# A fused cross-attention and expert feed-forward kernel: weight splits, tile transposition and waits moved to other places in their queues

## Chip, cores and metric

The kernel runs on one core of one Trainium2 chip, as one launch. The metric is the device time in microseconds; of several runs the median is given. The profile is one further execution of the same program, recorded by the hardware profiler.

## What is computed

A batch of 16 sequences with 100 tokens of 256 channels passes through one decoder layer: cross-attention to a context of 361 tokens with 192 channels (16 heads of 64), then a feed-forward layer with one shared expert and seven switched ones, of which each token takes one.

```python
def xattn(x, y, Wq, Wkv, Wproj, bproj):
    q = (x @ Wq)...                      # 16 heads of 64
    k, v = (y @ Wkv)...
    atten = softmax(einsum('bhid,bhjd->bhij', q, k) * 64 ** -0.5)
    return einsum('bhij,bhjd->bhid', atten, v)... @ Wproj + bproj

def ffn(x):
    shared_out = swiglu(x, sw1, sw2, sw3)
    probs = sigmoid(clip(x @ router_w.T + routing_bias, -50.0, 50.0))
    topk_probs, topk_idx = top_k(probs, 1)
    switched = sum over e of where(topk_idx == e, p, 0) * swiglu(x, ew1[e], ew2[e], ew3[e])
    total_weight = clip(0.5 + p + 1e-8, 0.5, 2.0)
    return 0.5 / total_weight * shared_out + switched / total_weight

x = x + xattn(layernorm(x), ctx_768, ...)
x = x + ffn(layernorm(x))
```

All data are float32.

## The kernel before

Five engine queues are written by hand, each as one program, and they meet only at semaphores (`wait_ge`, `then_inc`). An instruction that waits holds all that stands behind it on its engine.

**Split operands.** Products that need more than the rounded format's accuracy are made of two parts. ScalarE or GpSimd rounds a matrix (`..._hi`), VectorE or GpSimd subtracts that from the original (`..._lo`), and TensorE adds three products (lo by hi, hi by lo, hi by hi) in PSUM. `w_rest` makes the low parts of the key and value weights, line 1300 those of the output weights (`wp_lo`, in three groups of 2, 2 and 4 pairs of heads), `rest_of_h` (L1358) those of the shared expert's hidden values, `split_up` those of a switched expert's first weights: half on VectorE (L1577, semaphore `rw_split`), half on GpSimd (L563, `rw_split_last`), with ScalarE's rounding ahead of both (L1130).

**Attention.** 128 steps, one for a batch and a pair of heads; eight steps make a batch. Step n holds on TensorE the scores of pair n (L697), in odd steps the values times probabilities of two pairs (L721), in even steps from 4 on the output projection of two pairs (L735), the transposition of the probabilities of step n − 1 (L751), and projections of keys and values for later steps (L606 to L625). In step 4 the key projection needs the last key columns (`w_split` at 6). VectorE's step n has `nmax` (L1255), `kT_lo` (L1228), a wait for ScalarE's exponentials, `rinv` (L1266), the copy of the transposed probabilities (L1277), in odd steps `o_lo` (L1281), and then what that step has besides: the key weights' last columns in step 3, `wp_lo` in steps 3, 5 and 7, statistics of x. GpSimd splits q of step n + 1, multiplies the probabilities by `rinv` (L515) and splits the next context batch `y_raw` (L473 to L481). SyncE issues, when the key columns are split, the load of the shared expert's weights, a fill of the row buffer `xs_dram` with zeros, and the load of `y_raw` of batch 2 (L404). The first and the last 16 steps or so are written out; those between are a loop.

**Shared expert.** Four chunks of four batches. A chunk has six `shared_up` blocks (L811), a silu on ScalarE, a multiplication on VectorE (L1352), the split of the hidden values, and `shared_down` (L854); `shared_acc` (L1481) adds to `x_sb`, and SyncE stores the chunk to `out` (`base_stored`).

**Switched experts.** Rows are sorted by expert through `xs_dram` with indirect DMAs, each expert's rows begin at a new tile of 128. There are at least NT_MIN = 13 and at most NT = 19 tiles; here there are 15, known only at run time. Tile t takes a transposition (L879) of tile t + 1, the first products (L904), silu and product (L1613), the down products of tile t − 1 (L915), and the transposition of the hidden values (L923). VectorE's `finish` scales the result into `y_out` (L1596, `idx_ready`) and makes the row numbers (L1598, `ry_ready`); GpSimd's `add_tile` adds the rows to `out` with an indirect DMA (L554, `y_added`). The low parts of even tiles lie over the buffer `xr`, those of odd tiles (`w_up_lo1`) over the first 2816 columns of `x_sb`, which are batches 0 to 10, and `w_up_hi1` over `xnT`. From tile 13 on GpSimd asks for each tile number whether it is in use (`pool.If`), splits, adds, and waits for that add. Experts 3 to 6 are loaded late, two and two (L429), among the tiles' own loads (L420).

Of the kernel before, what the change touches and what calls it, by code (L numbers as in the profile page):

```python
# [6 lines left out]
F32 = mybir.dt.float32  # L7
# [4 lines left out]
ALU = mybir.AluOpType  # L12
# [32 lines left out]
WP_STEP = (2, 4, 6)  # L45
# [15 lines left out]
CHB = 4  # L61
# [34 lines left out]
def build(nc, x, ylay, wq, wkv, wproj, bproj, eye, router, rbias, experts, consts, out):  # L96
    xs_dram = nc.dram_tensor("xs_dram", (NTX * T, XW), F32, kind="Internal").ap()
    with ExitStack() as ctx:
# [3 lines left out]
        def sem(name):  # L102
            return ctx.enter_context(nc.semaphore(name))
# [101 lines left out]
        with ExitStack() as first:  # L205
# [57 lines left out]

        x_hi_ready, x_split, gu_in_psum, silu_ready, h_raw_ready, h_hi_ready, h_ready, down_ready, xacc_ready, base_stored = (sem(n) for n in (
            "x_hi_ready", "x_split", "gu_in_psum", "silu_ready", "h_raw_ready", "h_hi_ready", "h_ready", "down_ready", "xacc_ready", "base_stored"))

# [25 lines left out]
        def past(t, n):  # L292

            return not isinstance(t, int) or t > n
# [15 lines left out]
        def more_chunks(c, ahead=1):  # L310

            return c + ahead < CHUNKS
# [17 lines left out]
        def static(it):  # L330
            return isinstance(it, int)
# [40 lines left out]
        def _(sp):  # L372
# [41 lines left out]
            def store_base(c):  # L414

                sp.wait_ge(xacc_ready, c * CHB + CHB)
                sp.dma_start(out.rearrange("b q c -> q b c")[:, bass.ds(c * CHB, CHB), :], x_sb[:, bass.ds(c * CHB, CHB), :]).then_inc(base_stored, 16)

# [44 lines left out]
        def _(pool):  # L463
# [105 lines left out]
            split_up(0)  # L569
            pool.wait_ge(base_stored, 16 * CHUNKS)  # L570
            split_up(1)
            for t in range(1, NT_MIN):
                split_up(t + 1)
                add_tile(t - 1)
            for i in range(2):
                pool.wait_ge(y_added[i], 16 * ((NT_MIN - i) // 2))
            for t in range(NT_MIN, NT + 1):
                if t < NT:
                    with pool.If(used > t):
                        split_up(t + 1)  # L580
                with pool.If(used > t - 1):
                    add_tile(t - 1)
                    pool.wait_ge(y_added[(t - 1) % 2], 16 * ((t - 1) // 2 + 1))

        @block.tensor
        def _(pe):
# [278 lines left out]
            def shared_chunk(c):  # L865
                if past(c, 0):
                    for m in range(1, IC):
                        shared_up(c, m)
                if more_chunks(c):
                    shared_up(c + 1, 0)  # L870
                shared_down(c)
                if not past(c, 0):
                    count_tokens()
# [8 lines left out]
            for c in range(CHUNKS):  # L882
                if not more_chunks(c):
                    transpose_tile(0, 0)
                shared_chunk(c)
# [5 lines left out]
            def routed(t, par, last=False):  # L891
# [14 lines left out]
                if past(t, 0):  # L906

                    e = expert_of(pe, t - 1)
                    wait_late(pe, e)
                    pe.wait_ge(rhT_ready, t)  # L910
                    if past(t, 1):
                        pe.wait_ge(ry_ready, t - 1)
                    for m in range(IC):
                        rows = 128 if m < IC - 1 else IR
                        mm = pe.matmul(ps[:, 5, 0:C], hT_rt[1 - par][:rows, m, :],  # L915
                                       w_ex[:rows, bass.ds(e, 1), CC * W13 + m * C:CC * W13 + (m + 1) * C].rearrange("p o n -> p (o n)"), start=m == 0, stop=m == IC - 1)
                    mm.then_inc(ry_in_psum, 1)
# [263 lines left out]
        def _(dve):  # L1181
# [67 lines left out]
            def step(it, u):  # L1249
# [10 lines left out]
                if static(it) and n == 2:  # L1260
                    w_rest(4, VALUE, V_COLS[1])
                if static(it) and it == B // 2 - 1:
                    meanwhile(u)
# [18 lines left out]
                if not (static(b) and b == 0):  # L1282
# [9 lines left out]
                    if g == 5:  # L1292
                        x1_variance(bo)
                if static(it) and n == 3:
                    w_rest(5, KEY, K_COLS[3])
                if static(it) and n - 1 in WP_STEP:

                    groups = WP_GROUPS[WP_STEP.index(n - 1)]
                    dve.wait_ge(wp_hi_ready, n // 2)
                    dve.tensor_tensor(wp_lo[:, groups], wp_raw[:, groups], wp_hi[:, groups].bitcast(F32), ALU.subtract).then_inc(wp_ready, 1)  # L1300
                if static(it) and it == 0 and u == 4:
# [254 lines left out]
            def shared_chunk(c):  # L1556
                rest_of_h(c, 0)
                for m in range(1, IC):
                    shared_h(c, m)
                if more_chunks(c):  # L1560
                    mult_h(c + 1, 0)
                for j in range(CHB):
                    shared_acc(c, j)
# [15 lines left out]
            shared_chunk(2)  # L1579
            tile_in_T(0, 0)  # L1580

# [18 lines left out]
            def routed(t, par, last=False):  # L1600
# [4 lines left out]
                if not past(t, 0):  # L1605
                    e = expert_of(dve, 0)
                    with dve.If(e > EARLY - 1):
                        split_up(0, e, 0)
                if past(t, 0):
                    split_up(t + 1, expert_of(dve, t + 1), 1 - par)  # L1610

# [52 lines left out]
```

## Time and profile before

| | |
|---|---|
| median of 3 runs | 819.7 us (818.82 to 819.85) |
| the profiled execution | 818.86 us |
| its span, first to last instruction | 817.1 us |
| granted TensorE clock, mean | 0.991 |
| busy: TensorE, VectorE, ScalarE, GpSimd | 786.6, 479.0, 419.6, 442.6 us |
| DMA | 40.48 MB, 50 GB/s in the mean |

Times in the views are microseconds from the start of the span. The ends of matmuls are modelled, so the bracket with TensorE's idle time can be a little shorter than the time by which it was late.

### The profile page before, as it was taken

How to read it: one execution, taken by the hardware profiler on the slowest of the kernel's cores; microseconds unless marked ns; L12 is line 12 of the kernel's file. 1: busy time of each engine (PE TensorE's matmuls, PEld its weight loads, DVE VectorE, ACT ScalarE, POOL GpSimd, SP SyncE). 2: the span in 40 equal slices, each digit the busy share in tenths (PEclk: the TensorE clock that was granted, in tenths of full speed). 3: DMA queues.
4: the chain of work that ended last, by engine and by line, in shares of the span. 5: the costliest groups of instructions: out<-in, count | busy, mean ns of one | idle time of the engine just before them, and what ended most of it. 6: DMA issues, size and time to landing. Idle time of an engine off the chain costs nothing.

```text
span 817.1 us, 17299 instructions
## 1 busy us (share of the span) xinstructions
PE 786.6 (96%) x6106; PEld 664.4 (81%) x6107; DVE 479.0 (59%) x1028; ACT 419.6 (51%) x1109; POOL 442.6 (54%) x533
## 2 busy tenths in 40 slices
PE   8899999999999999999999999999999997999994
PEld 6778888888888888888888888888889986888873
DVE  3677656656565665656566565567776444455552
ACT  5555555555555555555555555555654333455651
POOL 3566656565565656556565656655500711566663
PEclk9999999999999999999999999999999999999997
DMA  8370000000000000000000000000061314812211
GB/s 288 130 211 19 2 20 2 19 3 15 18 0 18 0 18 2 17 18 0 18 0 18 2 19 1 2 1 2 1 282 68 92 50 180 315 29 32 35 15 18
DMA packets 18800, 40.48 MB, mean 50 GB/s; under 512 B 2396, under 2 KB 14180, under 8 KB 17732
## 3 DMA queue, kind: packets, MB, share of 16 engines
q1 hardware_dynamic: 15428, 36.23, 13.0%
q0 software_dynamic: 3184, 3.30, 2.5%
q10 hardware_dynamic: 144, 0.37, 0.2%
q8 instruction: 27, 0.44, 0.2%
q14 instruction: 17, 0.14, 0.1%
HBM read 32.06 MB, written 8.16 MB: 49 GB/s over the span
## 4 chain that ended last, share of the span: by engine, by line
PE 88%; DVE 3%; issue 2%; ACT 2%; DMA 2%; POOL 2%; DVEq 0%; POOLq 0%; ACTq 0%
PE ps L619 11%; PE ps L751 11%; PE ps L606 10%; PE ps L721 9%; PE ps L697 8%; PE ps L904 7%; PE ps L735 6%; PE ps L591 6%; PE ps L854 5%; PE ps L915 4%; PE ps L625 4%; PE ps L811 4%; PE ps L611 1%; PE ps L923 1%; DMA out<-y_out,idx 1%
## 5 line engine op out<-in xcount | busy, mean ns | idle before, releaser
L515 POOL TENSOR_TENSOR probs<-probs,rinv 100x722 f32<-100x722 f32 x128 | 178.4, 1393 | 197.5 <-DVE rinv L1266 197.4
L1255 DVE TENSOR_REDUCE nmax<-ps 100x2 f32<-100x722 f32 x128 | 116.3, 909 | 116.8 <-PE ps L697 116.5
L999 ACT ACTIVATE probs<-ps,nmax 100x361 f32<-100x361 f32 x256 | 141.5, 559 | 66.2 <-DVE nmax L1255 66.2
L965 ACT ACTIVATE v_sb<-ps 121x512 f32<-121x512 f32 x96 | 57.3, 598 | 163.4 <-PE ps L625 163.4
L751 PE MATMUL ps<-ident,probs 100*121 100x100 f32 x768 | 106.4, 275 | 0.0
L751 PEld LDWEIGHTS ps<-ident,probs 100*121 100x121 f32 x768 | 95.3, 186 | 7.9
L1277 DVE COPY pT<-ps 121x600 f32<-121x600 f32 x128 | 98.3, 768 | 2.5 <-PE ps L751 2.3
L563 POOL TENSOR_TENSOR w_up_lo<-w_ex,w_up_hi 128x1408 fp32r<-128x1408 f32 x16 | 53.5, 3342 | 55.9 <-DMA out<-x_sb 27.1
L721 PEld LDWEIGHTS ps<-pT,v_sb 121*64 121x64 f32 x1536 | 67.6, 137 | 16.6 <-issue 15.9
L721 PE MATMUL ps<-pT,v_sb 121*64 121x100 f32 x1536 | 80.0, 253 | 0.4 <-ACT v_sb L965 0.3
L1266 DVE RECIPROCAL rinv<-rsum 100x2 f32<-100x2 f32 x128 | 21.3, 166 | 98.9 <-ACT probs L999 98.5
L949 ACT ACTIVATE kT_hi<-ps 128x362 fp32r<-128x362 f32 x128 | 60.0, 469 | 33.7 <-PE ps L611 33.7
L1228 DVE TENSOR_TENSOR kT_lo<-ps,kT_hi 128x362 fp32r<-128x362 f32 x128 | 67.0, 524 | 1.0 <-ACT kT_hi L949 1.0
L500 POOL TENSOR_TENSOR q_hi<-q_raw,one 128x100 fp32r<-128x100 f32 x128 | 47.0, 367 | 24.5 <-ACT q_raw L955 18.2
L697 PE MATMUL ps<-kT_hi,q_lo 64*100 64x362 f32 x256 | 55.7, 336 | 1.5 <-ACT probs L999 0.7
L502 POOL TENSOR_TENSOR q_lo<-q_raw,q_hi 128x100 fp32r<-128x100 f32 x128 | 51.0, 398 | 10.0
L591 PE MATMUL ps<-xnT,wq_sb 128*128 (+1 forms) x256 | 54.0, 336 | 1.6 <-ACT xnT L989 1.6
L611 PE MATMUL ps<-yb_ll,w_hi 64*128 64x362 f32 x128 | 54.6, 430 | 0.0
L697 PE MATMUL ps<-kT_lo,q_hi 64*100 64x362 f32 x256 | 52.8, 324 | 0.0
L697 PE MATMUL ps<-kT_hi,q_hi 64*100 64x362 f32 x256 | 52.5, 320 | 0.0
L999 ACT ACTIVATION_READ_ACCUMULATOR probs<-ps,nmax 100x1 f32 x256 | 50.4, 197 | 0.0
L625 PE MATMUL ps<-w_hi,yb_ll 64*121 64x512 f32 x96 | 46.6, 490 | 0.0
(182 smaller groups left out, 1904.7 us busy)
## 6 DMA issues: line engine op xcount, KB each, us to landing
w_ex<-experts SPq DMA_DIRECT2D x7, 2176.0 KB, 13.8
y_raw<-ylay SPq DMA_DIRECT2D x15, 364.0 KB, 3.1
xs_dram<-zeros SPq DMA_DIRECT2D x1, 2838.0 KB, 19.6
w_sh<-experts SPq DMA_DIRECT2D x1, 2176.0 KB, 9.3
xs<-xs_dram SPq DMA_DIRECT2D x16, 129.0 KB, 2.1
out<-x_sb SPq DMA_DIRECT2D x4, 400.0 KB
w_sh<-wkv SPq DMA_DIRECT2D x3, 512.0 KB, 8.2
x_sb<-x SPq DMA_DIRECT2D x3, 400.0 KB
```

The costliest lines, as they stand in the source:

```text
L515: pool.tensor_tensor(probs[:, buf, :, 0:LKV], probs[:, buf, :, 0:LKV], rinv[:, buf, :].unsqueeze(2).broadcast_to([LQ, 2, LKV]), ALU.mult). ...
L591: last = pe.matmul(acc, wq_sb[:, k, cols], xnT[:, k, bass.ds(it * TWO, TWO)], start=k == 0, stop=k == CC - 1)
L606: pe.matmul(acc[:, 0:LKE], w[:, KEY, a, cols], y[:, par, 0:LKE], start=i == 0, stop=False)
L619: pe.matmul(acc[:KT, :], y[:, par, rows], w[:, VALUE, a, cols], start=m == 0, stop=False)
L625: pe.matmul(acc[:KT, :], yb_ll[half_of_rows, par, rows], w_hi[half_of_rows, VALUE, 1, cols], start=False, stop=True).then_inc(v_in_psum, 1)
L697: last = pe.matmul(ps_s[:LQ, h, 0:LKE], qq[rows, buf, :], kk[rows, buf, :], start=m == 0, stop=m == 2)
L721: last = pe.matmul(ps_o[64 * h:64 * h + 64, i * LQ:(i + 1) * LQ], v_sb[:, j, cols], pT[:, i, j, h, :], start=j == 0, stop=j == NKT - 1)
L751: last = pe.transpose(ps_t[:KT, h, j * LQ:(j + 1) * LQ], probs[:, 1 - buf, h, j * KT:(j + 1) * KT], ident[:LQ, :LQ])
L999: last = act.activation(probs[:, buf, h, 0:LKV], ps_s[:LQ, h, 0:LKV], ACT.Exp, bias=nmax[:, buf, h:h + 1], scale=1.0, accum_out=rsum[:, bu ...
L1228: dve.tensor_tensor(kT_lo[:, g % 2, :], acc[:, 0:LKE], kT_hi[:, g % 2, :].bitcast(F32), ALU.subtract).then_inc(kq_lo_ready, 1)
L1255: dve.tensor_reduce(nmax[:, buf, :], ps_s[:LQ, :, 0:LKV], AX.X, ALU.max, negate=True).then_inc(nmax_ready, 1)
L1277: dve.tensor_copy(pT[:, 1 - buf, :, :, :].rearrange("p j h q -> p h j q"), ps_t[:KT, :, 0:NKT * LQ].rearrange("p h (j q) -> p h j q", j=NK ...
```

## The change

Seven edits, without a change in what is computed:

1. VectorE, steps 3, 5 and 7: the part of `wp_lo` stands ahead of the wait for the exponentials. The last key columns' `w_rest` goes from the end of step 3 to the same place of step 4.
2. TensorE: the transposition of tile 0 stands between the first products of the last shared chunk and its down products, not ahead of the chunk. VectorE's `tile_in_T(0, 0)` stands behind the chunk's last `rest_of_h`.
3. The last chunk's store has its own semaphore, `last_stored`. GpSimd splits tile 1's weights when the other three are stored, and waits for `last_stored` ahead of the first add.
4. VectorE, tile 0: `split_up` of tile 1 stands behind `tile_in_T(1)`, ahead of the wait for the silu, and waits for three stores, not four.
5. TensorE: the down products wait for `idx_ready` of the tile before, not for `ry_ready`.
6. GpSimd: the wait for all adds up to tile 11 goes. Behind an add stands the wait for the add before it.
7. GpSimd: a third test per tile number, `used == t`, holds the wait for the very last add.

```diff
@@ sync: store_base
-                sp.dma_start(out...).then_inc(base_stored, 16)
+                sp.dma_start(out...).then_inc(base_stored if more_chunks(c) else last_stored, 16)
@@ gpsimd
             split_up(0)
-            pool.wait_ge(base_stored, 16 * CHUNKS)
+            pool.wait_ge(base_stored, 16 * (CHUNKS - 1))
             split_up(1)
+            pool.wait_ge(last_stored, 16)
             for t in range(1, NT_MIN):
                 split_up(t + 1)
                 add_tile(t - 1)
-            for i in range(2):
-                pool.wait_ge(y_added[i], 16 * ((NT_MIN - i) // 2))
+
+            def wait_added(t):
+                pool.wait_ge(y_added[t % 2], 16 * (t // 2 + 1))
+
             for t in range(NT_MIN, NT + 1):
                 if t < NT:
                     with pool.If(used > t):
                         split_up(t + 1)
                 with pool.If(used > t - 1):
                     add_tile(t - 1)
-                    pool.wait_ge(y_added[(t - 1) % 2], 16 * ((t - 1) // 2 + 1))
+                    wait_added(t - 2)
+                with pool.If(used == t):
+                    wait_added(t - 1)
@@ tensor: shared_chunk
                 if more_chunks(c):
                     shared_up(c + 1, 0)
+                else:
+                    transpose_tile(0, 0)
                 shared_down(c)
...
             for c in range(CHUNKS):
-                if not more_chunks(c):
-                    transpose_tile(0, 0)
                 shared_chunk(c)
@@ tensor: routed
                     if past(t, 1):
-                        pe.wait_ge(ry_ready, t - 1)
+                        pe.wait_ge(idx_ready, t - 1)
@@ vector: step
                 if static(it) and n == 2:
                     w_rest(4, VALUE, V_COLS[1])
+                if static(it) and n - 1 in WP_STEP:
+                    groups = WP_GROUPS[WP_STEP.index(n - 1)]
+                    dve.wait_ge(wp_hi_ready, n // 2)
+                    dve.tensor_tensor(wp_lo[:, groups], ...).then_inc(wp_ready, 1)
+                if static(it) and n == 4:
+                    w_rest(5, KEY, K_COLS[3])
...
-                if static(it) and n == 3:
-                    w_rest(5, KEY, K_COLS[3])
-                if static(it) and n - 1 in WP_STEP:
-                    groups = WP_GROUPS[WP_STEP.index(n - 1)]
-                    dve.wait_ge(wp_hi_ready, n // 2)
-                    dve.tensor_tensor(wp_lo[:, groups], ...).then_inc(wp_ready, 1)
@@ vector: shared_chunk
                 if more_chunks(c):
                     mult_h(c + 1, 0)
+                else:
+                    tile_in_T(0, 0)
...
             shared_chunk(2)
-            tile_in_T(0, 0)
@@ vector: routed
-                if past(t, 0):
-                    split_up(t + 1, expert_of(dve, t + 1), 1 - par)
+                e = expert_of(dve, t + 1)
+                if not past(t, 0):
+                    dve.wait_ge(base_stored, 16 * (CHUNKS - 1))
+                split_up(t + 1, e, 1 - par)
...
                 if past(t, 0):
                     finish(t, par)
-                else:
-                    dve.wait_ge(base_stored, 16 * CHUNKS)
-                    split_up(1, expert_of(dve, 1), 1)
```

## Rows read from the trace of the kernel before

**Rows 1.** The page's first part: busy time, share of the span, instructions.

```profile
PE 786.6 (96%) x6106; PEld 664.4 (81%) x6107; DVE 479.0 (59%) x1028; ACT 419.6 (51%) x1109; POOL 442.6 (54%) x533
```

**Rows 2.** Timeline of TensorE, steps 4 to 8: start, duration, instruction, [idle before].

```profile
36.37 0.33 PE L735 MATMUL ps<-wp_hi,o_lo 128*100 128x256 f32 x1 [3.08 <-DVE wp_lo L1300]
...
41.31 0.38 PE L697 MATMUL ps<-kT_hi,q_lo 64*100 64x362 f32 x2
...
46.55 0.33 PE L735 MATMUL ps<-wp_hi,o_lo 128*100 128x256 f32 x1
...
49.90 0.39 PE L697 MATMUL ps<-kT_hi,q_lo 64*100 64x362 f32 x2
...
56.18 0.33 PE L735 MATMUL ps<-wp_hi,o_lo 128*100 128x256 f32 x1 [1.69 <-DVE wp_lo L1300]
```

**Rows 3.** Timeline of VectorE, steps 3 and 7.

```profile
35.53 0.69 DVE L1300 TENSOR_TENSOR wp_lo<-wp_raw,wp_hi 128x512 fp32r<-128x512 f32 x1
...
51.98 0.52 DVE L1228 TENSOR_TENSOR kT_lo<-ps,kT_hi 128x362 fp32r<-128x362 f32 x1
53.32 0.17 DVE L1266 RECIPROCAL rinv<-rsum 100x2 f32<-100x2 f32 x1 [0.82 <-ACT probs L999]
...
54.08 0.36 DVE L1281 TENSOR_TENSOR o_lo<-ps,o_hi 128x200 fp32r<-128x200 f32 x1
54.36 1.68 DVE L1300 TENSOR_TENSOR wp_lo<-wp_raw,wp_hi 128x1024 fp32r<-128x1024 f32 x1
```

**Rows 4.** Stretches: length, busy time of five engines, granted clock, DMA.

```profile
38.00:40.50 2.50, 2.50 (x8) 2.09 (x8) 1.96 (x7) 0.28 (x2) 1.47 (x2) 0.50 1.00 425
```

**Rows 5.** Timeline of GpSimd, steps 7 and 8.

```profile
53.57 1.39 POOL L515 TENSOR_TENSOR probs<-probs,rinv 100x722 f32<-100x722 f32 x1 [1.64 <-DVE rinv L1266]
...
59.71 0.79 POOL L473 TENSOR_TENSOR ya_hi<-y_raw,one 128x364 fp32r<-128x364 f32 x1
```

**Rows 6.** The tile y_raw, first 110 us: issues and landings.

```profile
L404 SPq DMA_DIRECT2D y_raw<-ylay x3: 333/747/11180, 36.7 to 75.2; - x3
...
DMA to landing us min/median/max: 3.1/9.2/19.6
```

**Rows 7.** Timeline of TensorE from the last shared chunk on.

```profile
666.32 0.63 PE L811 MATMUL ps<-x_hi,w_lo 128*128 128x400 f32 x2 [0.34 <-DVE hT L1352]
...
692.89 1.19 PE L904 MATMUL ps<-w_up_lo,xsT_hi 128*128 128x512 f32 x2 [1.88 <-DVE w_up_lo L1577]
...
701.85 0.38 PE L879 MATMUL ps<-ident,xs 128*128 128x128 f32 x2
...
709.47 0.38 PE L879 MATMUL ps<-ident,xs 128*128 128x128 f32 x2
...
794.62 0.50 PE L904 MATMUL ps<-w_up_lo,xsT_hi 128*128 128x512 f32 x1 [0.51 <-POOL w_up_lo L563]
...
803.47 3.05 PE L915 MATMUL ps<-w_ex,hT 128*128 x12 [1.39 <-DVE idx L1598]
```

**Rows 8.** DMA issues, 684 to 693 us: KB each, us to landing.

```profile
xs<-xs_dram SPq DMA_DIRECT2D x1, 129.0 KB, 13.4
```

**Rows 9.** Timeline of GpSimd, switched experts.

```profile
688.10 3.16 POOL L563 TENSOR_TENSOR w_up_lo<-w_ex,w_up_hi 128x1408 fp32r<-128x1408 f32 x1 [27.10 <-DMA out<-x_sb]
...
804.00 1.55 POOL L554 DMA_INDIRECT out<-y_out,idx  x1 [0.81 <-DVE idx L1598]
809.25 1.56 POOL L554 DMA_INDIRECT out<-y_out,idx  x1 [3.70 <-issue]
```

**Rows 10.** Timeline of VectorE, the last tile.

```profile
807.23 0.16 DVE L1598 SCALAR_TENSOR_TENSOR idx<-meta,idx_f 128x1 uint32<-128x1 f32 x1
```

**Rows 11.** Timeline of ScalarE, the last tile.

```profile
802.71 0.26 ACT L1153 ACTIVATE hT<-ps 64x128 f32<-64x128 f32 x1
```

**Rows 12.** Instructions of GpSimd's queue behind the last add, by line.

```profile
L581 POOLq COMPARE_BRANCH  x5: 41/45/50, 813.0 to 814.1; - x5
...
L98 POOLq DRAIN  x1: 2607/2607/2607, 814.2 to 814.2; - x1
```

More of the change, by code:

```diff
@@ L262, in build @@
             "xr_meta", "xr_ready", "xs_written"))
-        x_hi_ready, x_split, gu_in_psum, silu_ready, h_raw_ready, h_hi_ready, h_ready, down_ready, xacc_ready, base_stored = (sem(n) for n in (
-            "x_hi_ready", "x_split", "gu_in_psum", "silu_ready", "h_raw_ready", "h_hi_ready", "h_ready", "down_ready", "xacc_ready", "base_stored"))
+        x_hi_ready, x_split, gu_in_psum, silu_ready, h_raw_ready, h_hi_ready, h_ready, down_ready, xacc_ready, base_stored, last_stored = (sem(n) for n in (
+            "x_hi_ready", "x_split", "gu_in_psum", "silu_ready", "h_raw_ready", "h_hi_ready", "h_ready", "down_ready", "xacc_ready", "base_stored", "last_stored"))
         xsT_in_psum, xsT_ready, rgu_in_psum, rsilu_ready, rh_ready, rhT_in_psum, rhT_ready, ry_in_psum, idx_ready, ry_ready = (sem(n) for n in (
@@ L416, in store_base @@
                 sp.wait_ge(xacc_ready, c * CHB + CHB)
-                sp.dma_start(out.rearrange("b q c -> q b c")[:, bass.ds(c * CHB, CHB), :], x_sb[:, bass.ds(c * CHB, CHB), :]).then_inc(base_stored, 16)
+                sp.dma_start(out.rearrange("b q c -> q b c")[:, bass.ds(c * CHB, CHB), :], x_sb[:, bass.ds(c * CHB, CHB), :]).then_inc(base_stored if more_chunks(c) else last_stored, 16)
             def load_tile(t, par):
@@ L1261, in step @@
                     w_rest(4, VALUE, V_COLS[1])
+                if static(it) and n - 1 in WP_STEP:
+                    groups = WP_GROUPS[WP_STEP.index(n - 1)]
+                    dve.wait_ge(wp_hi_ready, n // 2)
+                    dve.tensor_tensor(wp_lo[:, groups], wp_raw[:, groups], wp_hi[:, groups].bitcast(F32), ALU.subtract).then_inc(wp_ready, 1)
+                if static(it) and n == 4:
+                    w_rest(5, KEY, K_COLS[3])
                 if static(it) and it == B // 2 - 1:
@@ L1293, in step @@
                         x1_variance(bo)
-                if static(it) and n == 3:
-                    w_rest(5, KEY, K_COLS[3])
-                if static(it) and n - 1 in WP_STEP:
-                    groups = WP_GROUPS[WP_STEP.index(n - 1)]
-                    dve.wait_ge(wp_hi_ready, n // 2)
-                    dve.tensor_tensor(wp_lo[:, groups], wp_raw[:, groups], wp_hi[:, groups].bitcast(F32), ALU.subtract).then_inc(wp_ready, 1)
                 if static(it) and it == 0 and u == 4:
```

## The prediction

> **What bounds the kernel now.** I read four views. The page first: TensorE is busy for 786.6 of 817.1 us [rows 1]. A microsecond of work saved elsewhere is worth nothing; one in which TensorE stood still is worth itself, if nothing next in line is late. So the next view is TensorE's timeline, and in it the idle times in brackets. Between 60 and 640 us there are none. They sit in two places: the first eight head-pair steps, and everything behind the last shared chunk. The change touches both and leaves the loop of the steps as it is.
>
> In the first place TensorE stands 3.08 and then 1.69 us, both times for `wp_lo` [rows 2]. VectorE's timeline of the same steps says why: in step 3 the split of the last key columns and then `wp_lo` are queued behind `o_lo`, so `wp_lo` is done at 36.22; in step 7 it starts at 54.36 [rows 3]. The clock went with it: at 38 to 40.5 us the granted clock is 0.50, which is the lower level of 1.2 GHz, after 3.08 us of idle TensorE [rows 4]. After 1.69 us it did not fall. In the second place TensorE waits 1.88 us for tile 1's `w_up_lo`, again followed by slow products, and at the end it is late at 794.62 and at 803.47 [rows 7].
>
> **The first steps.** In step 3, `wp_lo` moves ahead of the wait for the exponentials. Its input was rounded long before, its 0.69 us fit the 0.82 us in which VectorE waits there in every step [rows 3], and the key columns' split, 0.9 us and bound by ScalarE's rounding, leaves the path to the projection: TensorE needs it only in step 4, behind the projection, a transposition and a value product. It still ends at 35.5, since `wp_lo` begins at 35.53 right behind it [rows 3]. Without the wait the projection starts at 33.3, and TensorE comes to the first product that needs those columns 2.3 us later, at 35.6 to 35.7. The new cover is just long enough; that is 0 to 0.1 us lost. Gain of the idle time: 3.08 us.
>
> Then the clock. From projection to next scores is 46.55 to 49.90, 3.35 us, at full clock, and 36.37 to 41.31, 4.94 us, behind the stall [rows 2]. The difference of 1.59 us comes back if the stall goes. Together 4.67 us; with the slow clock kept, 3.08.
>
> Step 5 moves too. TensorE did not wait there, so I count nothing; a `wp_lo` of 0.69 us lies in the same 0.82 us.
>
> Step 7: `kT_lo` ends at 52.50 and `rinv` starts at 53.32. The double-sized `wp_lo` does not fit. Where it stands today it takes 1.68 us, but it starts at 54.36 inside GpSimd's multiplication of the probabilities, 53.57 to 54.96 [rows 3, 5], and ends 1.08 us behind that one's end. In the new slot GpSimd has yet to receive `rinv`, so I take 1.1 us: `wp_lo` ends at 53.6, and `rinv` is late by 0.28. `o_lo` started 0.76 behind `rinv` and took 0.36, so `o_lo` is ready at 54.72, and the product follows 0.14 behind as it does today (56.04 to 56.18): 54.86 in place of 56.18. Gain 1.32. If it takes the full 1.68 us, `rinv` comes at 54.18 and the gain is 0.74; 1.69 is all there is. A page speaks against these slots: the Trainium skill, "SBUF — State Buffer", section "SBUF: two separate sides", has VectorE and GpSimd share a port pair as "an exclusive lock, not a bandwidth split", so a split that meets GpSimd's split of q would push it or be pushed by a whole instruction. The 1.68 us in place of 1.1 agree with it, and by that rule step 3's `rinv` would be some 0.2 us late, which the 0.8 us between `o_lo` and the projection absorb; the sum would be the same.
>
> What is late next: TensorE is now 6 us ahead, while one thing keeps its absolute time. The loads of the shared weights, the zero fill and then `y_raw` of batch 2 start when the key split is done, at 35.5 as before. That `y_raw` load is issued at 36.7 and lands 19.6 us later, at 56.3 [rows 6]. GpSimd asks for it behind the probabilities of step 8, at 59.71 today with nothing to wait for [rows 5], now at 53.7. It will stand some 2.6 us; queued behind it are the q split of step 10 and the probabilities of step 9. TensorE asks for the first at about 58.7, and copy and split need 1.6 us, so a landing up to 57.1 costs nothing. Margin 0.8 us: I count zero.
>
> **The last shared chunk.** `tile_in_T(0)` and the transposition of tile 0 go behind the last gate products. VectorE's short copies no longer stand ahead of the multiplication for which TensorE waited 0.34 us at 666.32 [rows 7]; the two transposing matmuls (0.38 us) fall into a later wait for `h_lo`. Between 0.34 and 0.72; I take 0.6. The load of tile 2 on SyncE waits for that copy too, so it is issued some 12 us later, ahead of the last store; it is needed at 690 and such loads take a few us.
>
> **The second routed tile.** GpSimd waits 27.10 us for the last chunk's store before it splits tile 1's weights at 688.10 [rows 9], and VectorE does its half behind the h products. With three stores asked for, both splits run up to 10 us sooner. On VectorE it goes between `tile_in_T(1)` and the wait for the silu, over 3 us of idle queue for a split of 1.6, so the h products are not pushed. GpSimd's 3.16 us lie under the down products. TensorE loses the 1.88 us wait and, if the clock then holds, the slow products: from 692.89 to tile 3's transposition at 701.85 is 8.96 us, the whole next period only 7.62 (701.85 to 709.47) [rows 7]. That is 1.34 at least, 3.2 together, and TensorE would come to tile 3 at 698.6. But tile 3's rows are loaded behind two expert loads of 2176 KB: issued at about 686.1, landed 13.4 us later, at 699.5 [rows 8]. TensorE will stand there until 699.6. Gain 701.85 − 699.6 = 2.25 us. Bounds: 1.25 if the load lands a microsecond later, 3.2 if it does not hold TensorE. If the clock still falls, TensorE reaches tile 3 at about 699.9, and little changes.
>
> **The end.** GpSimd splits tile 14's weights only when an add has landed; TensorE is late for them at 794.62, by 0.51 us on idle time alone [rows 7]; I take 0.6. The last down product waits for VectorE's `idx` [rows 7]; `idx_ready` is given one instruction sooner, so what is left is ScalarE's copy, done at 802.97 [rows 11], and 0.14 us: 803.1, not 803.47, 0.37. The last add: its `idx` is ready at 807.39 [rows 10] and an add starts 0.81 us behind that, as at 804.00 [rows 9], so 808.20 would do, but it started at 809.25, behind the wait for the add before: 1.05. In all 2.02. Against it stands one more test per tile number: four more false ones behind the last landing. Seven such tests lie between 813.0 and 814.1 [rows 12], 0.16 us each: 0.6. The drain of 2.61 us behind them I leave as it is; if it ends at a set time after the last add, the 0.6 vanish. Gain 1.42, from 0.5 (a drain that grows) to 2.02.
>
> Replacing `ry_ready` by `idx_ready` inside the loop is worth nothing: no wait there.
>
> **Sum.** 4.67 + 1.32 + 0.6 + 2.25 + 1.42 = 10.3 us. Lows: 3.08 + 0.74 + 0.34 + 1.25 + 0.5 = 5.9. Highs: 4.67 + 1.69 + 0.72 + 3.2 + 2.02 = 12.3. The profiled execution took 818.86 us, span 817.1; 10.3 less is 808.6. The median of the runs is 0.84 higher, 819.7, so I say 809.4.
>
> **Rivals.**
> A, the clock still falls in the first steps: for it, GpSimd and VectorE chains are tight there, so TensorE keeps small gaps; against it, with no stall of 3 us the row at 1.69 us kept the full clock. 1.59 us less: 811.0.
> B, the end keeps its time: a longer drain or dearer tests eat the 1.42 us. Nothing in the trace tells the drain's cause. 810.8.
> C, tile 3's load does not hold TensorE: 1 us more, 808.4. For it: the load lands late only because expert loads are ahead, and their order on 16 engines may shift. Against it: nothing in their issue changes.
> D, slower: the `y_raw` load behind the zero fill holds GpSimd, then q and TensorE. From a landing at 57.1 on, each microsecond costs one. To be no faster, it would have to land at 67.4, 11 us later than it did; the same load with a quiet queue lands in 3.1 us [rows 6]. Time if it lands at 69: 821.
>
> **Chances.** The forecast, all terms inside their bounds: 0.62. A 0.10, B 0.11, C 0.08, D 0.03, the rest, a cause that I don't see, 0.06. A change under 0.2% (1.6 us) could not be told from none. Faster: 0.95; within 0.2%: 0.02; slower: 0.03. The range takes in A, B, C and two shortfalls at once, 807.4 to 812.4.
>
> **What would show it.** TensorE's waits without `wp_lo` at step 4 and with at most 0.5 us at step 8; granted clock 1.00 from 30 to 45 us; GpSimd idle some 2.6 us before `ya_hi` of batch 2 on a DMA; no wait at tile 1's `w_up_lo`, but one of about 1 us at tile 3's transposition (`issue` or DMA); adds of the last tiles not followed by idle GpSimd; last tests 0.6 us longer. I am wrong if the first products behind step 4 are still slow, if `ya_hi` passes its wait on to TensorE, or if the end has a new wait on GpSimd.

## The result and the profile after

The changed kernel takes 808.03 us (median of 4 runs, 807.67 to 808.3) where the kernel before takes 819.61 us (4 runs beside it, 818.82 to 819.85). The ratio is 0.9856, 95% interval 0.9843 to 0.9869: faster by 11.6 us, where 10.3 us were forecast. The profiled execution took 807.67 us, its span is 805.9 us against 817.1 us, so 11.2 us are to be found in the trace. The other 0.4 us are how the two profiled executions lie in their medians.

The page first, to be read against [rows 1]. TensorE did the same work, and its busy time is only 2.1 us less: 9.1 of the 11.2 us were idle time of TensorE, the rest mostly products at the lower clock.

```profile
PE 784.5 (97%) x6106; PEld 663.3 (82%) x6107; DVE 475.1 (59%) x1028; ACT 420.0 (52%) x1109; POOL 441.8 (55%) x533
```

TensorE's timeline in the first steps of the changed kernel answers to [rows 2] (start, duration, instruction, idle time before it in brackets):

```profile
9.30 0.54 PE L655 MATMUL ps<-ident,hT 100*128 100x100 f32 x4 [0.40 <-DVE hT L1214]
...
32.63 0.36 PE L740 MATMUL ps<-wp_hi,o_lo 128*100 128x256 f32 x1
...
36.10 0.39 PE L702 MATMUL ps<-kT_hi,q_lo 64*100 64x362 f32 x2
...
49.52 0.36 PE L740 MATMUL ps<-wp_hi,o_lo 128*100 128x256 f32 x1 [0.32 <-DVE o_lo L1293]
```

The 3.08 us in front of the projection of step 4 are gone. The scores of step 5 begin 5.21 us earlier (41.31 to 36.10), but 0.60 us of this was there already at the scores of step 4 (32.59 to 31.99), and 0.59 at the first transposition (9.89 to 9.30), ahead of every edit. The first load of x landed sooner: VectorE's statistics of it start at 5.33 (second line) and started at 5.92. TensorE in the kernel before, and then VectorE in the changed one:

```profile
9.89 0.54 PE L650 MATMUL ps<-ident,hT 100*128 100x100 f32 x4 [1.19 <-DVE hT L1209]
```

```profile
5.33 0.75 DVE L1197 BATCH_NORM_STATS2 stats<-x_sb 100x6 f32<-100x256 f32 x2 [4.44 <-DMA x_sb<-x]
```

So 4.61 us belong to the edits of steps 3 and 4. The projection of step 8 comes 6.66 us earlier (56.18 to 49.52), 1.45 us more, and waits 0.32 us instead of 1.69.

The granted clock in the stretches from 33 to 40 us, against 0.50 in [rows 4] (length, busy time of the five engines, granted clock, DMA share and GB/s):

```profile
33.00:36.00 3.00, 3.00 (x21) 2.41 (x21) 2.77 (x7) 2.10 (x7) 1.18 (x3) 1.00 0.20 41
36.00:40.00 4.00, 4.00 (x45) 3.42 (x45) 3.71 (x11) 2.90 (x8) 3.27 (x5) 1.00 0.92 337
```

VectorE in steps 3 and 7 answers to [rows 3]:

```profile
29.13 0.68 DVE L1271 TENSOR_TENSOR wp_lo<-wp_raw,wp_hi 128x512 fp32r<-128x512 f32 x1
30.04 0.17 DVE L1278 RECIPROCAL rinv<-rsum 100x2 f32<-100x2 f32 x1 [0.22 <-ACT probs L1004]
...
47.22 1.21 DVE L1271 TENSOR_TENSOR wp_lo<-wp_raw,wp_hi 128x1024 fp32r<-128x1024 f32 x1
48.36 0.15 DVE L1278 RECIPROCAL rinv<-rsum 100x2 f32<-100x2 f32 x1
```

In step 3 `wp_lo` fills the wait for the exponentials, and 0.22 us of that wait are left. In step 7 `wp_lo` takes 1.21 us (1.68 before), `rinv` follows without a gap, and that is the 0.32 us wait of TensorE.

GpSimd answers to [rows 5, 9]; its own `q_lo` of step 4 met `wp_lo`:

```profile
29.18 0.89 POOL L502 TENSOR_TENSOR q_lo<-q_raw,q_hi 128x100 fp32r<-128x100 f32 x1
...
33.23 0.40 POOL L502 TENSOR_TENSOR q_lo<-q_raw,q_hi 128x100 fp32r<-128x100 f32 x1
...
55.79 0.79 POOL L473 TENSOR_TENSOR ya_hi<-y_raw,one 128x364 fp32r<-128x364 f32 x1 [2.61 <-DMA y_raw<-ylay]
...
671.33 3.22 POOL L563 TENSOR_TENSOR w_up_lo<-w_ex,w_up_hi 128x1408 fp32r<-128x1408 f32 x1 [17.00 <-ACT w_up_hi L1135]
...
792.68 1.55 POOL L554 DMA_INDIRECT out<-y_out,idx  x1 [1.33 <-DVE idx L1604]
797.58 1.56 POOL L554 DMA_INDIRECT out<-y_out,idx  x1 [3.34 <-DVE idx L1604]
```

GpSimd's wait for `y_raw` is 2.61 us, in no row of TensorE. The split of tile 1's weights now waits for ScalarE's rounding and not for a store, and starts 16.8 us sooner. The last add waits for its indices and not for the add before it.

TensorE from the last shared chunk on, to be read against [rows 7]:

```profile
667.61 0.36 PE L859 MATMUL ps<-w_hi,h_lo 64*100 64x256 f32 x1 [1.07 <-DVE h_lo L1363]
...
676.21 0.42 PE L886 MATMUL ps<-ident,xs 128*128 128x128 f32 x2 [0.63 <-issue]
676.38 0.72 PE L909 MATMUL ps<-w_up_lo,xsT_hi 128*128 128x512 f32 x2
...
682.45 1.12 PE L928 MATMUL ps<-ident,hT 128*128 128x128 f32 x6 [1.99 <-DVE hT L1622]
...
683.65 1.20 PE L909 MATMUL ps<-w_up_lo,xsT_hi 128*128 128x512 f32 x2
...
692.39 0.38 PE L886 MATMUL ps<-ident,xs 128*128 128x128 f32 x2
...
792.87 3.05 PE L920 MATMUL ps<-w_ex,hT 128*128 x12 [1.05 <-ACT hT L1158]
```

Tile 1's products at 683.65 wait for nothing. But they are slow: 1.20 us where later ones of the same shape take 0.71. The granted clock fell behind the 1.99 us in which TensorE waits for the first tile's `hT`:

```profile
682.00:683.00 1.00, 0.55 (x5) 0.55 (x6) 0.40 (x2) 0.00 (x0) 0.00 (x0) 0.97 0.99 418
683.00:686.00 3.00, 3.00 (x11) 2.47 (x10) 0.99 (x4) 2.39 (x4) 0.00 (x0) 0.50 1.02 435
```

And tile 3's transposition, at 692.39, stands behind no wait.

GpSimd's queue at the end, against [rows 12]:

```profile
L98 POOLq DRAIN  x1: 2607/2607/2607, 803.0 to 803.0; - x1
```

The 11.2 us, place by place: 0.60 head; 4.61 first steps; 1.45 from there to step 8; 0.78 last shared chunk; 2.02 second routed tile (tile 3 9.46 us earlier, 701.85 to 692.39); 1.74 at the end. The chunk's part is read at the transposition of tile 1, which starts 7.44 us earlier than in the kernel before (683.65 to 676.21), with 6.66 us brought along:

```profile
683.65 0.41 PE L879 MATMUL ps<-ident,xs 128*128 128x128 f32 x2 [0.63 <-issue]
```

### The profile page after: what moved, and what is told of

The parts are those of the page before. It is cut to its first block, busy times and chain, and to the rows that moved or that the text cites. A ratio compares the mean times of both kernels' runs of the same rounds, so it can differ in the third digit from the quotient of the medians.

```text
span 805.9 us, 17307 instructions
## 1 busy us (share of the span) xinstructions
PE 784.5 (97%) x6106; PEld 663.3 (82%) x6107; DVE 475.1 (59%) x1028; ACT 420.0 (52%) x1109; POOL 441.8 (55%) x533
## 4 chain that ended last, share of the span: by engine, by line
PE 91%; issue 2%; DVE 2%; ACT 2%; POOL 1%; DMA 1%; ACTq 0%; POOLq 0%; DVEq 0%
PE ps L624 11%; PE ps L756 11%; PE ps L611 10%; PE ps L726 9%; PE ps L702 8%; PE ps L909 7%; PE ps L740 6%; PE ps L596 6%; PE ps L920 5%; PE ps L816 5%; PE ps L859 5%; PE ps L630 4%; PE ps L928 2%; PE ps L616 1%; PE ps L680 1%
```

## The experiments

The kernel before ran beside each group: 819.2 us for e1 to e4, 818.64 for e5 to e8, 819.64 for e9 to e12. Where two kernels of different groups are told apart by less than a microsecond, it is by the rows of their traces, which stand beside the medians.

**One edit of the first steps at a time.** To the kernel before, only the last key columns' split moved to step 4 (`e1_key_only`); then only `wp_lo` moved ahead of the exponentials (`e2_wp_only`).

```diff
 # e1
-                if static(it) and n == 3:
-                    w_rest(5, KEY, K_COLS[3])
...
+                if static(it) and n == 4:
+                    w_rest(5, KEY, K_COLS[3])
```

```diff
 # e2
                 if static(it) and n == 2:
                     w_rest(4, VALUE, V_COLS[1])
+                if static(it) and n - 1 in WP_STEP:
+                    groups = WP_GROUPS[WP_STEP.index(n - 1)]
+                    dve.wait_ge(wp_hi_ready, n // 2)
+                    dve.tensor_tensor(wp_lo[:, groups], wp_raw[:, groups], wp_hi[:, groups].bitcast(F32), ALU.subtract).then_inc(wp_ready, 1)
...
-                if static(it) and n - 1 in WP_STEP:
...
```

> The kernel before with one move alone: the last key columns' split goes from the end of step 3 to step 4; wp_lo stays where it was. Theory 1, the key split was what kept wp_lo late: behind o_lo it is then done at 32.6, ahead of the 33.3 at which TensorE asks for it. No wait at step 4, full clock behind it, 4.6 us gained; the 1.7 us of step 7 stay: about 815.0 us. Theory 2, it is wp_lo's own place that counts: wp_lo is still late in step 4 and less than 1 us is gained: 818.8.

Measured: 814.42 us (813.97 to 815.92), ratio 0.9941 (0.9925 to 0.9958) to the kernel before, which took 819.2 us on that chip. Theory 1 holds.

> The kernel before with wp_lo ahead of the wait for the exponentials in steps 3, 5 and 7, but the last key columns' split left at the end of step 3. Theory 1: no wait at step 4, but the split holds VectorE until 35.5, so the maximum of step 4 is 2.2 us late and TensorE waits about 1.1 us for the exponentials at the scores of step 5; step 7 gains 1.4. In all 4.67 - 1.1 + 1.4 = 5.0 us: 814.7. Theory 2, wp_lo alone makes the whole gain of the first steps: 6.1 us, 813.6, with no wait at step 5.

Measured: 814.33 us (814.18 to 815.08), ratio 0.9939 (0.9922 to 0.9955). Theory 1 holds in size, but not in place. TensorE's waits of the first of the two kernels, and then of the second:

```profile
41.82 0.33 PE L735 MATMUL ps<-wp_hi,o_lo 128*100 128x256 f32 x1 [0.22 <-DVE wp_lo L1300]
...
51.32 0.33 PE L735 MATMUL ps<-wp_hi,o_lo 128*100 128x256 f32 x1 [1.56 <-DVE wp_lo L1300]
```

```profile
36.60 0.40 PE L606 MATMUL ps<-ya_hi,w_hi 128*128 128x362 f32 x1 [1.41 <-DVE kT_lo L1228]
...
51.11 0.36 PE L735 MATMUL ps<-wp_hi,o_lo 128*100 128x256 f32 x1 [0.31 <-DVE o_lo L1286]
```

Either edit alone frees the projection of step 4 and keeps the clock at 1.00. Alone, the key split's move leaves the 1.56 us at step 8 (and puts 0.22 at step 6). Alone, `wp_lo`'s move leaves the key split where it holds VectorE: `kT_lo` of step 4, queued behind it, is late, and TensorE waits 1.41 us for it at the key projection of that step, not at the scores where I had put it. So the two edits overlap. They give 4.8 and 4.9 us alone and 6.1 together (4.61 + 1.45 in the traces), since 3.1 us of stall and the clock's 1.5 can be freed once only.

**The second routed tile alone** (`e3_second_tile`): the kernel before with the store's own semaphore and both halves of the split early.

```diff
 # pool
-            pool.wait_ge(base_stored, 16 * CHUNKS)
+            pool.wait_ge(base_stored, 16 * (CHUNKS - 1))
             split_up(1)
+            pool.wait_ge(last_stored, 16)
 # vector, each_tile
+                e = expert_of(dve, t + 1)
+                if not past(t, 0):
+                    dve.wait_ge(base_stored, 16 * (CHUNKS - 1))
+                split_up(t + 1, e, 1 - par)
```

> The kernel before with edits 3 and 4 alone (three stores in place of four, VectorE's split of tile 1 ahead of the silu). Theory 1, the clock falls behind the 2.0 us wait for the h products of tile 0 by itself: the wait for w_up_lo goes, tile 1's products are still slow at the start, TensorE reaches tile 3's transposition without a wait: 2.0 us gained, 817.7. Theory 2, the load of tile 3's rows holds TensorE: clock 1.00 at tile 1, then a wait of about 1.2 us ahead of tile 3: 2.25 us gained, 817.4, but with another trace.

Measured: 817.32 us (815.88 to 818.16, 7 runs), ratio 0.9972 (0.9961 to 0.9984). The two theories are 0.3 us apart and the runs spread over 2.3 us, so the times don't choose between them. The profiled execution is theory 2, with the clock at 1.00 at the second tile:

```profile
683.18 0.41 PE L880 MATMUL ps<-ident,xs 128*128 128x128 f32 x2 [0.62 <-issue]
...
689.40 0.87 PE L924 MATMUL ps<-ident,hT 128*128 128x128 f32 x6 [1.99 <-DVE hT L1617]
690.11 0.38 PE L880 MATMUL ps<-ident,xs 128*128 128x128 f32 x2
...
697.05 0.87 PE L924 MATMUL ps<-ident,hT 128*128 128x128 f32 x6
699.15 0.44 PE L880 MATMUL ps<-ident,xs 128*128 128x128 f32 x2 [1.23 <-DMA xs<-xs_dram]
```

The same 1.99 us of idle TensorE, and here no slow product behind it; instead TensorE is at tile 3 too soon and stands 1.23 us for its rows. From tile 1's transposition to tile 3's are 15.97 us, 2.23 less than before (683.65 to 701.85), where the forecast had 2.25. The changed kernel's profiled execution went the other way. Two covers lie over the same time, and which one shows differs; the arrival at tile 3 hardly does.

**The end alone** (`e4_tail`): the kernel before with the last adds' waits one tile later and `idx_ready` for `ry_ready`.

```diff
                 with pool.If(used > t - 1):
                     add_tile(t - 1)
-                    pool.wait_ge(y_added[(t - 1) % 2], 16 * ((t - 1) // 2 + 1))
+                    wait_added(t - 2)
+                with pool.If(used == t):
+                    wait_added(t - 1)
```

> The kernel before with edits 5, 6 and 7 alone (idx_ready, waits one tile later, a third test). Theory 1: the last add starts 2.2 us sooner, the tests behind its landing take 0.5 us longer, the drain keeps its 2.61 us: 1.7 us gained, 817.9. Theory 2, what is gained ahead of the last add is eaten by tests and drain: under 0.5 us, 819.2.

Measured: 817.63 us (816.56 to 818.56, 10 runs), ratio 0.9981 (0.9971 to 0.9991). Theory 1 holds: the last adds go at 801.49 and 806.39 where they went at 804.00 and 809.25 [rows 9], and the drain takes its 2.607 us again. Of the last add's 2.86 us, 0.65 were brought along (in this execution tile 3's transposition, far ahead of the last tiles, stands at 701.20 and not at 701.85), so 2.21 are of the end, as in the changed kernel.

```profile
801.49 1.55 POOL L554 DMA_INDIRECT out<-y_out,idx  x1 [1.33 <-DVE idx L1602]
806.39 1.56 POOL L554 DMA_INDIRECT out<-y_out,idx  x1 [3.34 <-DVE idx L1602]
```

**Clock or load at the second tile.** On top of the changed kernel: eight unused products in the first tile's 2.0 us wait, so that TensorE isn't idle (`e5_fill`); the same with tile 3's rows loaded ahead of the two late expert loads (`e6_fill_early`); the early load alone (`e11_early`). The filler's results go to a bank that nothing reads.

```diff
 # e5: tensor, each_tile
+                if not past(t, 0):
+                    for i in range(8):
+                        pe.matmul(ps[:, 7, 0:512], xsT_hi[:, 0, 0, :], w_up_hi[0][:, 0:512], start=True, stop=True)
 # e11: sync (e6 has both)
-            load_late(EARLY, EARLY + 2)
             load_next(2, 0)
+            load_late(EARLY, EARLY + 2)
```

> The changed kernel with eight products more on TensorE, into an unused bank, in the 2.0 us in which it waits for the h products of tile 0 (they take 1.9 us and nothing reads them). Theory 1, the clock fell because of that wait, and behind it lies the load of tile 3's rows: granted clock 1.00 at tile 1, TensorE comes 1.1 us sooner to tile 3's transposition, and finds its rows landing only 0.3 us or less ahead of its old time: it waits there some 0.8 us and the time falls by 0 to 0.3 us, 807.8. Theory 2, the load does not hold it: 1.1 us gained, 806.9. Theory 3, the clock falls for another cause: still slow products at tile 1, 808.0.

> As the kernel with eight products more, and the load of tile 3's rows issued ahead of the two late expert loads, not behind them. Theory 1: now neither clock nor load holds TensorE: 1.1 us gained against the changed kernel, 806.9. Theory 2, the load never held it: the same time as with the eight products alone.

> The changed kernel with the third tile's rows loaded ahead of the two late expert loads, and nothing else. Theory 1 (in the changed kernel's profiled execution the clock's fall behind the 2.0 us wait, not the load, set when the third tile began; either cover alone hides the other): the load alone gives little where the clock falls (808.0), and about 1.2 us where it does not (806.8); so a time between the two, 806.8 to 808.0. Rival (the load alone carried all that the pair of filler and early load gave): 806.3, as both together.

Measured: filler alone 807.58 us (807.3 to 807.78), ratio 0.9855 (0.9838 to 0.9871); both 806.31 (806.05 to 806.57), 0.984 (0.9824 to 0.9857), each beside the kernel before at 818.64; the early load alone 806.12 (806.09 to 806.36), 0.9835 (0.9819 to 0.985), beside 819.64. Tile 3's transposition in the filler kernel, and then in the one with the early load alone, where tile 1's first product stands ahead of it:

```profile
692.29 0.44 PE L886 MATMUL ps<-ident,xs 128*128 128x128 f32 x2 [1.07 <-DMA xs<-xs_dram]
```

```profile
683.32 0.71 PE L909 MATMUL ps<-w_up_lo,xsT_hi 128*128 128x512 f32 x2
...
690.82 0.38 PE L886 MATMUL ps<-ident,xs 128*128 128x128 f32 x2
```

With the clock held, TensorE waits 1.07 us for the load: 692.29, 0.10 ahead of the changed kernel. With the load early it is there at 690.82. I had expected the early load alone to help only in executions in which the clock holds, so between 806.8 and 808.0; all four runs are at 806.1 to 806.4, and the profiled one has the clock at 1.00:

```profile
683.00:686.00 3.00, 3.00 (x18) 2.52 (x16) 1.22 (x4) 2.62 (x4) 0.00 (x0) 1.00 0.99 424
```

So the rival was right here: the early load gives all that the pair gives, and the filler adds nothing. The landing time explains why; the view of SyncE's loads of `xs` shows it, of the changed kernel and then with the early load (three loads: duration in the queue, first and last start, then time to landing):

```profile
L420 SPq DMA_DIRECT2D xs<-xs_dram x3: 328/328/539, 678.7 to 693.8; - x3
...
DMA to landing us min/median/max: 7.5/10.8/13.5
```

```profile
L420 SPq DMA_DIRECT2D xs<-xs_dram x3: 327/328/332, 677.7 to 692.2; - x3
...
DMA to landing us min/median/max: 2.8/7.4/12.1
```

Issued at 678.7 behind two loads of 2176 KB, the rows land at 692.2; TensorE came at 692.39. Whether or not the clock falls, it could not have begun before. In the early order the same 129 KB land in 2.8 us.

The 1.57 us between 692.39 and 690.82 need both: the rows there in time, and the clock at 1.00. With the rows early and the clock fallen, TensorE would be at tile 3 near 692.4, as in the changed kernel, and the time near its 808.0; that is an estimate from the changed kernel's rows, and none of the four runs took that long.

Whether the early load has to do with the clock holding is open: the 1.99 us wait is the same in both kernels, and the clock behind it fell at once in the profiled executions of the changed kernel and of e1, e2 and e7, and held in those of e3, e8, e9 and e11. In the kernel before and in e10 the transposition behind the 1.99 us still ran at full speed (0.87 us), and the products were slow behind one more wait, of 1.88 and 0.53 us.

**The tests at the end** (`e7_nested`): the changed kernel with the test `used == t` inside `used > t - 1`, so that it is not asked for tiles that are not there.

```diff
                 with pool.If(used > t - 1):
                     add_tile(t - 1)
                     wait_added(t - 2)
-                with pool.If(used == t):
-                    wait_added(t - 1)
+                    with pool.If(used == t):
+                        wait_added(t - 1)
```

> The changed kernel with the test used == t inside the test used > t - 1, so that tile numbers not in use cost two tests, not three. Theory 1, tests add up behind the last landing at 0.13 to 0.16 us each: four fewer, 0.5 to 0.6 us gained, 807.5; the drain keeps 2.61 us. Theory 2, the drain ends at a set time after the last add: no gain, the drain is 0.5 us longer.

Measured: 807.24 us (807.08 to 807.7), ratio 0.9851 (0.9835 to 0.9867). Theory 1 holds.

```profile
798.09 1.56 POOL L554 DMA_INDIRECT out<-y_out,idx  x1 [3.34 <-DVE idx L1604]
```

From this add to the span's end, 805.9, are 7.8 us; in the changed kernel 8.3; before 7.85 [rows 9]. The drain is 2.607 us in all three, starting at 803.1 here. What grew were the tests, by 0.47 us, and the nested form gives all of it back.

**The load of y_raw** (`e8_zero_twice`): the changed kernel with the zero fill of 16 tiles issued a second time, to a buffer that nobody reads, between the first fill and the `y_raw` load.

```diff
 # sync
+            sp.dma_start(xs_more.rearrange("(t p) c -> p t c", p=T), zeros[:].unsqueeze(1).broadcast_to([T, NTX, XW])).then_inc(zero_done, 16)
 # pool
-            pool.wait_ge(zero_done, 16)
+            pool.wait_ge(zero_done, 32)
```

> The changed kernel with the zero fill of 2838 KB written a second time, to a buffer that nothing reads, ahead of the load of y_raw for batch 2. It lands some 10 us later, at about 65 us in place of 55.7. Theory 1, GpSimd's wait of 2.6 us is free only because the margin of 0.8 us holds: each microsecond past 56.5 costs one, 8 us or so lost, 816. Theory 2, other queues absorb it: under 2 us lost, 810.

Measured: 818.3 us (817.19 to 819.29, 10 runs), ratio 0.9989 (0.998 to 0.9999). The margin is real, and behind it the cost. GpSimd, then TensorE, then its clock:

```profile
64.42 0.79 POOL L475 TENSOR_TENSOR ya_hi<-y_raw,one 128x364 fp32r<-128x364 f32 x1 [11.27 <-DMA y_raw<-ylay]
```

```profile
66.14 0.62 PE L704 MATMUL ps<-kT_hi,q_lo 64*100 64x362 f32 x2 [7.87 <-POOL q_lo L504]
```

```profile
62.00:66.00 4.00, 0.00 (x0) 0.00 (x0) 0.00 (x0) 0.00 (x0) 1.50 (x4) 0.50 0.49 178
66.00:70.00 4.00, 3.85 (x16) 3.44 (x17) 1.52 (x3) 1.20 (x4) 2.98 (x5) 0.50 0.00 0
```

The landing moved by 8.63 us (55.79 to 64.42 for the copy behind it). TensorE's bracket says 7.87 us; by the starts of those scores, 58.09 in the changed kernel and 66.14 here, it came 8.05 us later:

```profile
58.09 0.37 PE L702 MATMUL ps<-kT_hi,q_lo 64*100 64x362 f32 x2
```

So 0.6 to 0.8 us were margin, where 0.8 was worked out. The kernel lost 10.3 us in the medians and 10.6 in the spans, not 8: the stall brings the lower clock up to 70 us and beyond. Rival D was under-priced by that.

**The last shared chunk** (`e9_chunk_old`): the changed kernel with tile 0's transposition and copies back in their old places.

```diff
 # tensor, shared_chunk and the loop over chunks
-                else:
-                    transpose_tile(0, 0)
                 shared_down(c)
...
             for c in range(CHUNKS):
+                if not more_chunks(c):
+                    transpose_tile(0, 0)
                 shared_chunk(c)
```

> The changed kernel with the first routed tile's transpositions and copies moved back to where they stood before, ahead of and behind the last shared chunk's products. Theory 1 (this edit carried the 0.78 us by which the changed kernel's last shared chunk gained beyond what came into it): about 808.8 us against the changed kernel's 808.0, TensorE waits at the last chunk's down products for VectorE's h_lo about 0.8 us more. Rival (the 0.78 us is the hand-over of an earlier shift, or the second tile's wait grows or shrinks by it): about 808.0, with the second tile's 2.0 us wait shorter by what the chunk lost.

Measured: 808.41 us (808.24 to 808.52), ratio 0.9862 (0.9847 to 0.9877). Tile 0's first product starts 0.71 us later (677.09 against 676.38), though this execution came 0.07 us sooner to the last chunk (a product of the chunk before stands at 653.95 against 654.02): 0.78 us, theory 1's amount. The span is only 0.5 us longer, and the median 0.4. Again the load of tile 3's rows:

```profile
692.77 0.44 PE L884 MATMUL ps<-ident,xs 128*128 128x128 f32 x2 [1.09 <-DMA xs<-xs_dram]
```

TensorE stands 1.09 us for it and is 0.38 us later than in the changed kernel. In this kernel too the chunk's gain is partly absorbed downstream. The rival (a shorter wait for the second tile) is wrong: that wait is 1.99 us again.

**VectorE's half of the split** (`e10_dve_late`): the changed kernel with that half back behind the first tile's h products, still asking for three stores.

```diff
-                e = expert_of(dve, t + 1)
-                if not past(t, 0):
-                    dve.wait_ge(base_stored, 16 * (CHUNKS - 1))
-                split_up(t + 1, e, 1 - par)
+                if past(t, 0):
+                    split_up(t + 1, expert_of(dve, t + 1), 1 - par)
...
+                else:
+                    dve.wait_ge(base_stored, 16 * (CHUNKS - 1))
+                    split_up(1, expert_of(dve, 1), 1)
```

> The changed kernel with VectorE's half of the second tile's gate and up split put back behind the first tile's h products, still behind three stores alone; GpSimd's half stays early. Theory 1 (VectorE's half, 1.6 us, then ends about 3.4 us behind the first tile's silu, ahead of the time at which TensorE needs the tile's weights only if the h transpositions and the first tile's down products hold it that long): VectorE's split is again the last releaser of the second tile's first products, which then start about 1 to 2 us later: 808.5 to 810. Rival (GpSimd's half alone carried the gain, since VectorE's half is done well ahead of need in either place): 808.0, no wait at the second tile's products, and perhaps a shorter wait for hT.

Measured: 808.45 us (807.47 to 808.7), ratio 0.9859 (0.9843 to 0.9876). Theory 1 in mechanism, a little below its size:

```profile
684.17 1.19 PE L909 MATMUL ps<-w_up_lo,xsT_hi 128*128 128x512 f32 x2 [0.53 <-DVE w_up_lo L1584]
...
693.09 0.38 PE L886 MATMUL ps<-ident,xs 128*128 128x128 f32 x2
```

A new wait of 0.53 us, and tile 3 is reached 0.70 us later than in the changed kernel, 0.09 of it brought along (tile 1's transposition is at 676.30 against 676.21). Of the 2.02 us of this stage, 1.4 are there without VectorE's move, by no longer asking for the fourth store; VectorE's place is worth 0.6 in the two traces and 0.4 in the medians.

**All three additions** (`e12_all`): filler, early load and nested test on the changed kernel.

> The changed kernel with all three additions: eight filler products in the first tile's wait for hT, the third tile's rows loaded ahead of the two late expert loads, and the test for the very last wait nested inside the one ahead of it. Theory 1 (the places are apart, so the gains add: 806.3 measured for the first two, less 0.5 us of tests at the end): 805.8 us. Rival (the nested test's gain is below what one execution differs from another): 806.3.

Measured: 805.74 us (805.62 to 807.25, 5 runs), ratio 0.9834 (0.9819 to 0.9848). Theory 1's number. Of its 2.3 us on the changed kernel, the early load gives 1.9 and the nested test 0.4; the filler is not needed. The changed kernel with the early load and the nested test, without filler, was not run.

## Why the prediction was right, and where not

**First steps (4.67 forecast, 4.61 measured).** From the scores of step 4 to the projection are 0.64 us, not 3.78: 3.14 us of idle time. From there to the next scores are 3.47 us, not 4.94: 1.47 us by the clock, which held at 1.00, where 1.59 were counted. The new cover for the key split was just long enough, as forecast: VectorE is done with it at 34.91, and no wait stands at step 4's products. Rival A is out. What e1 and e2 add is that this is one stall with two causes in series; the forecast priced it as one sum, which is right for both edits together.

**Step 7 (1.32, measured 1.45 from step 5 to step 8).** 0.10 us of it came before step 7, where the prediction says "TensorE did not wait there, so I count nothing". In the kernel before, step 5's `wp_lo` ends at 46.41 and the projection of step 6 follows 0.14 behind, at 46.55:

```profile
45.26 1.15 DVE L1300 TENSOR_TENSOR wp_lo<-wp_raw,wp_hi 128x512 fp32r<-128x512 f32 x1
```

From the scores of step 5 to that projection are 5.24 us before and 5.14 in the changed kernel (36.10 to 41.24): a wait too short for a bracket. Step 7 itself gave 1.35. `rinv` was to be late by 0.28 us. It starts 1.06 us behind the end of `kT_lo` (47.30 to 48.36), where 0.82 us lay before (52.50 to 53.32), so it is late by 0.24.

**GpSimd's wait for y_raw (2.6 us, no cost; measured 2.61, no cost).** e8 shows the margin (0.6 to 0.8 us) and that the price beyond it is higher than one for one: 10.3 us for a wait of 7.87.

**Last shared chunk (0.6, measured 0.78; the same by e9).** Just above the top of its bounds, 0.72, which counted the two transposing products and the 0.34 us wait: both came off the path. On this term e9's 0.4 us of time is the part that the load of tile 3 lets through.

**Second routed tile (2.25, measured 2.02).** The time is right and the place in the changed kernel's profile was not. The step that missed is "TensorE will stand there until 699.6": in the profiled execution the clock fell behind the first tile's wait, and no wait stands at tile 3. The other branch, that with a falling clock TensorE reaches tile 3 at about the same time, was priced at "little changes", and it is what the row shows; e3, e5 and e9 show the first branch (waits of 1.23, 1.07 and 1.09 us), and e11 that the load set a floor in both. So the time came out near the forecast because two covers happen to end together. Rival C was priced at 1 us; the early load is worth 1.57 us in the traces and 1.9 in the medians. One reason is the bracket: the prediction took 1.88 us for the wait at tile 1, but from tile 2's transposition to those products are 2.26 us before (690.63 to 692.89) and 0.14 in e11.

**The end (1.42, measured 1.74).** To the last add 2.21 us were gained, not 2.02. The term that was too small is the wait for tile 14's weights, 0.6: the kernel before takes 7.71 us from that tile's transposition (793.49) to the next one of hidden values (801.20), and 6.94 in the tile before (785.84 to 792.78), so 0.77 were lost there. The tests cost 0.47, not 0.6, or about 0.12 us for each of four. The drain did not move. Rival B is out.

**What no term held.** 0.60 us in front of step 3, where nothing was edited: a first load that landed earlier. The scores of step 4 start at 32.59 before and at 31.99 in the changed kernel, but also at 31.90 in e4, which has no edit in the first steps at all, and at 32.48 in e7, which has them all. So it is a difference of placement or of the single execution, not of an edit; which of the two stayed open. Without it the traces give 10.6 us against the 10.3 of the sum, with terms that missed both ways: 0.06 and 0.23 too much, 0.13, 0.18 and 0.32 too little.

The prediction also reads "Between 60 and 640 us there are none" of the idle times. The kernel before has nine there, 3.5 us in all and none above 0.95. They stand in the changed kernel just the same, so the sum does not change.

On the sharing of the port: `q_lo` at 29.18 started inside `wp_lo` and took 0.89 us, against 0.40 alone. Here GpSimd was the one that was held, and its probabilities waited 0.21 us for `rinv` behind it anyway; VectorE's `rinv` came 0.82 us behind `kT_lo`, as before, and not 0.2 late. The direction agrees with the whole-instruction hold of the Trainium skill, "SBUF — State Buffer", section "SBUF: two separate sides". In size, a start at `wp_lo`'s end (29.81) and 0.40 us more would have made 1.03 us, so the trace is 0.14 below it.

## What to carry to other kernels

Before a stall is priced, ask which load or wait will be reached too soon once it is gone: here the third tile's rows, issued behind two loads of 2 MB, held back 1.6 us of what the edits ahead of it had freed, and swapping two lines of issue order gave it back. Two edits that serve one stall do not add up: measured alone, each of the two here shows 4.8 or 4.9 us of 6.1. A bracket of idle time is a lower bound of what a wait costs; the distance between two starts, against the same distance in a step without the wait, is the better measure. A test per tile number is paid at the end for every tile that doesn't exist, so nest it.

## What was not expected of the hardware

- The granted clock after an idle TensorE of 1.99 us, the same wait in the same place: 0.50 in some profiled executions (the changed kernel, e7), 1.00 in others (e3, e8, e9, e11). After 3.08 us [rows 2, 4] and after 7.87 us (e8) it was 0.50.
- A load of 129 KB takes 13.5 us behind two of 2176 KB and 2.8 us ahead of them.
- GpSimd's last drain was 2.607 us in the trace of each kernel here, whatever number of tests stood ahead of it.
- `wp_lo` of 128x512 took 0.68 us at 29.13 and 1.04 us in e1, where it stood behind `o_lo` beside GpSimd's probabilities; the one of 128x1024 took 1.21 and, before, 1.68 [rows 3].
